# The product with tile numbers in a one-hot sort: from Pool to VectorE

**Profiler page.** The page is one execution under the profiler, slowest core; times in us unless marked ns, Lnnn a source line. Parts: engine busy times, 40 slices in busy tenths (PEclk is TensorE's granted clock), DMA queues, the critical chain, the costliest instruction groups (busy, mean ns, idle before and its releaser), DMA issues.

```text
span 1104.8 us, 25756 instructions
## 1 busy us (share of the span) xinstructions
PE 913.9 (83%) x7798; PEld 682.6 (62%) x7798; DVE 783.8 (71%) x3866; ACT 549.2 (50%) x1342; POOL 597.4 (54%) x742
## 2 busy tenths in 40 slices
PE   7736999999935888888888888888884389999996
PEld 7724888888713555565555555656552268888885
DVE  5595666666656788887888888888874855556553
ACT  5432334333312667776677666776663323334332
POOL 4045666666432556665655556656331566667662
PEclk9999999999955999999999999999996589999998
DMA  9074111111085334444343333444300611111110
GB/s 279 1 157 106 44 43 47 45 44 44 28 206 136 104 99 104 117 110 109 104 106 98 105 91 100 115 117 103 103 3 1 157 43 43 43 40 48 43 42 18
DMA packets 77867, 92.40 MB, mean 84 GB/s; under 512 B 9284, under 2 KB 68364, under 8 KB 72488
## 3 DMA queue, kind: packets, MB, share of 16 engines
q1 hardware_dynamic: 69160, 73.62, 25.7%
q0 software_dynamic: 8576, 17.13, 5.7%
HBM read 58.74 MB, written 30.08 MB: 80 GB/s over the span
## 4 chain that ended last, share of the span: by engine, by line
PE 54%; DVE 23%; ACT 10%; DMA 6%; issue 5%; POOL 1%; SPq 1%; POOLq 0%; ACTq 0%; DVEq 0%
PE bank L1416 11%; DVE bank L1183 10%; PE bank L1370 6%; PE bank L1372 6%; PE bank L1371 5%; PE bank L1381 5%; ACT prob L857 4%; DMA q_stack<-negmaxT 4%; PE bank L1440 3%; DVE k_stack L1064 3%; DVE maxs L1183 2%; PE bank L1502 2%; PE bank L1321 2%; PE bank L1486 2%; PE bank L1445 2%
## 5 line engine op out<-in xcount | busy, mean ns | idle before, releaser
L1183 DVE CUSTOM_DVE_ANT_0 bank<-bank,mask_qk 128x256 f32<-128x256 f32 (+1 forms) x1024 | 330.8, 388 | 81.0 <-PE bank L1465 76.0
L658 POOL TENSOR_SCALAR_AFFINE_SELECT prob<-prob 128x512 f32<-128x512 f32 x256 | 158.4, 635 | 201.5 <-ACT prob L857 201.3
L857 ACT ACTIVATE prob<-bank 128x512 f32<-128x512 f32 x384 | 219.2, 606 | 39.9 <-PE bank L1481 25.9
L1149 DVE SCALAR_TENSOR_TENSOR ffn_space<-ffn_space,prob,bank 128x256 f32<-128x256 f32 x268 | 116.9, 477 | 143.9 <-ACT ffn_space L766 140.9
L762 ACT COPY ffn_space<-bank 128x256 f32<-128x256 f32 x268 | 86.7, 376 | 247.4 <-PE bank L1381 247.4
L600 POOL DMA_INDIRECT prob<-token_rows,ids x134 | 137.9, 1029 | 47.4 <-issue 43.7
L1416 PE MATMUL bank<-down_s,ffn_space 128*128 x1072 | 151.5, 284 | 1.3 <-ACT ffn_space L762 1.3
L1416 PEld LDWEIGHTS bank<-down_s,ffn_space 128*128 128x128 f32 x1072 | 129.9, 191 | 24.3 <-issue 22.5
L1183 DVE DVE_READ_ACCUMULATOR2_ANT maxs<- 128x1 f32 x1024 | 142.1, 139 | 0.0
L1481 PE MATMUL bank<-q_stack,k_stack 98*128 98x256 bf16 x512 | 98.5, 274 | 11.8 <-DMA q_stack<-negmaxT 11.4
L1465 PE MATMUL bank<-k_stack,q_stack 96*128 96x256 bf16 x512 | 95.9, 280 | 11.8 <-DMA k_stack<-qk_parts 9.2
(11 more groups left out here) (179 smaller groups left out, 1831.5 us busy)
## 6 DMA issues: line engine op xcount, KB each, us to landing
q_stack<-qk_parts SPq DMA_DIRECT2D x32, 576.0 KB
k_stack<-qk_parts SPq DMA_DIRECT2D x96, 192.0 KB
qk_parts<-ffn_space SPq DMA_DIRECT2D x64, 192.0 KB, 2.3
token_rows<-rows SPq DMA_DIRECT2D x16, 528.0 KB, 8.5
rows<-x SPq DMA_DIRECT2D x8, 520.0 KB, 7.2
rows<-in_x SPq DMA_DIRECT2D x8, 512.0 KB, 7.2
prob<-token_rows,ids POOLq DMA_INDIRECT x134, 2.6
x<-norm_space,ids POOLq DMA_INDIRECT x67, 2.3
```

The lines of the kernel that those rows point to most:

```text
L658: g.affine_select(out=some, in_=some, compare_op=ALU.is_ge, fill=0.0, base=0, pattern=[[0, 4], [1, P]], channel_multiplier=-1).then_inc(pr ...
L857: s_.activation(dst, src[:, :], ACT.Exp).then_inc(st_free, 1)
L1149: ins = v_.scalar_tensor_tensor(hid[:, w, h], silu[:, w, h], slot_rows[:, u, W0 + e:W0 + e + 1], UP[w][:, h], ALU.mult, ALU.mult)
L1183: ins = v_.tensor_tensor_reduce(src[:, j * keys:(j + 1) * keys], src[:, j * keys:(j + 1) * keys], mask_qk[:, 0:keys], 1.0, LEAST, ALU.add, ...
```

**Timings so far.**

- median of 3 runs: 1110.02 us (1108.95 to 1111.51)
- the profiled execution's own time: 1106.53 us
- its span in the profile: 1104.8 us
- TensorE (PE) busy: 913.9 us, 83%
- VectorE (DVE) busy: 783.8 us, 71%
- Pool busy: 597.4 us, 54%
- ScalarE (ACT) busy: 549.2 us, 50%
- mean granted clock of TensorE: 0.951

**Computes.**

```python
def ffn(x):
    macro = sigmoid(x @ macro_w)                         # (tokens, 4)
    mv, mi = top_k_normalized(macro, 1)                  # one group for each token
    uv, ui = top_k_normalized(sigmoid(einsum('td,gde->tge', x, micro_w)), 2)
    w = (one_hot(mi) * mv)[:, :, None] * scattered(uv, ui)   # (tokens, 4, 2)
    h = silu(einsum('td,edf->tef', x, gate_w)) * einsum('td,edf->tef', x, up_w)
    return einsum('te,tef,efd->td', w, h, down_w)

x = x + 0.5 * ffn(layernorm(x))
x = x + attention(layernorm(x))      # 16 heads of 8 channels, softmax in blocks of 64
x = x + 0.5 * ffn(layernorm(x))
```

**Patch.** VectorE's `hot`, which issues the two comparisons of a step, issues the product with the tile numbers behind them, after a wait for the slot comparison's semaphore. Pool's `sort` is gone. Pool's FFN has a wait ahead of its memset: for the last product of attention, since the memset writes a buffer that attention reads.

```diff
@@ -576,19 +576,6 @@
                     if i == 2:
                         fill_sources(2 * i + 2)
 
-            def sort(r):
-
-                def numbers(i, w):
-                    step_ = HOTS * i + w
-                    wait_apart(pool, inv_slot, r * STEPS + step_ + 1)
-                    g.tensor_tensor(slot_num[:, w, 1, :, :], slot_hot[:, w, :, :],
-                                    tile_no[:, bass.ds(INV * step_, INV)].unsqueeze(1).to_broadcast([P, SLOTS, INV]),
-                                    ALU.mult).then_inc(inv_tile, 1)
-
-                for i in range(0, STEPS // HOTS):
-                    for w in range(HOTS):
-                        numbers(i, w)
-
             def ffn(r):
                 last = (SLOTS - HEAD) // RING
 
@@ -610,6 +597,7 @@
                     fetch(i + (u + AHEAD) // RING, (u + AHEAD) % RING)
 
                 pool.wait_ge(weights_lo, 1)
+                wait(pool, pv_done, 4 * BATCH * r)
                 step(g.memset(slot_rows[:, :, :], 0.0))
                 pool.wait_ge(inv_ids, r + 1)
                 pool.wait_ge(rows_out, 16 * 8 * (r + 1))
@@ -691,11 +679,9 @@
                 attention_loop(pool, iteration)
 
             router()
-            sort(0)
             ffn(0)
             ones_of_values()
             attention()
-            sort(1)
             ffn(1)
 
 
@@ -1064,6 +1050,10 @@
                         v_.tensor_tensor(hot_[:, w, :, :], iota[:, 0:width, :],
                                          where_[:, bass.ds(INV * step_, INV)].unsqueeze(1).to_broadcast(
                                              [P, width, INV]), ALU.is_equal).then_inc(ready, 1)
+                    dve.wait_ge(inv_slot, r * STEPS + step_ + 1)
+                    v_.tensor_tensor(slot_num[:, w, 1, :, :], slot_hot[:, w, :, :],
+                                     tile_no[:, INV * step_:INV * (step_ + 1)].unsqueeze(1).to_broadcast(
+                                         [P, SLOTS, INV]), ALU.mult).then_inc(inv_tile, 1)
 
                 for w in range(HOTS):
                     hot(0, w)
```

**Estimate beforehand.** The prediction took VectorE to set the pace in each of the two sorts. Its terms summed as 1110.0 - 5.8 + 0.6 - 1.4 + 0.7 = 1104.1 us, range 1101.5 to 1107.0.

**After the run.** Faster: a run takes 0.8% less time than it did.

| | before | after |
|---|---|---|
| median of 7 runs each | 1110.02 us (1107.92 to 1114.40) | 1101.79 us (1098.47 to 1103.97) |
| ratio, 95% interval | | 0.992 (0.9899 to 0.9941) |
| the profiled execution's own time | 1106.53 us | 1099.99 us |
| its span | 1104.8 us | 1098.2 us |
| VectorE busy, instructions | 783.8 us, 3866 | 775.2 us, 3898 |

The kernel became faster by 8.2 us by the medians; the interval of the ratio is 6.5 to 11.2 us. Behind the change L1050 is the line of the two comparisons, L1054 that of the product on VectorE, L1068 makes `slot_group`, L1076 the list `ids`, and L601 is the memset.

What follows compares the result with a forecast made beforehand.

Steps and rivals of the forecast that it cites:

- the price of 0.7 us for Pool's memset at its new place: Ahead of or beside each sort's first operations, the memset may hold VectorE up: +0.7 us in all.
- The main cause: In the sorts' steps, Pool's multiplication already lies on VectorE's path; taking it away saves 0.18 us a step, 5.8 us.
- The step: One sort step on VectorE: 0.23 + 0.34 + 0.23 = 0.80 us instead of 0.98, over 32 steps 5.8 us less.
- the semaphore ahead of the product: Wait before VectorE's product in each step: 0.02 us allowed, +0.6 us in all.
- The operations behind the last step: VectorE's small operations behind each sort's steps, overlapped by Pool's memset: 0.7 us less per sort with Pool silent, 1.4 us.
- the two engines evidently take turns: VectorE's first comparison and Pool's multiplication in a step alternate; the comparison took 298 ns with Pool idle, median 722.
- ScalarE and TensorE would follow: In a sort step both engines have slack and should keep up with the shorter step; no time was added.
- the four terms as forecast: Whole kernel: steps -5.8 us, semaphore +0.6, operations behind the last step -1.4, memset at its new place +0.7.

**Why the prediction had the main cause right and the gain 2.3 us short.**

The kernel took 1101.79 us, 8.2 us less than before; forecast were 1104.1 us, 5.9 us less. The median lies 0.3 us inside the lower edge of the range of 1101.5 to 1107.0 us, and 0.992, the ratio measured (0.9899 to 0.9941), times 1110.02 is 1101.1 us, just below it. The step that failed in kind is the price of 0.7 us for Pool's memset at its new place: it cost nothing. The rest of the miss is one of size, most of it in the length of a step.

The main cause, as forecast: in the kernel before, Pool's multiplication lay on VectorE's path though no wait showed it. VectorE's first comparison was issued while Pool multiplied and ended only behind it, so that it took 0.72 us where 0.29 are its own. With the product on VectorE a step of the sort takes 0.75 us and not 0.98, and the 32 steps give 6.4 us (the first step of each sort had taken 0.55 us only). That it was Pool's reading and not a wait for data is shown by three runs of the changed kernel with one more operation on Pool in each step, for a result that nobody uses: a product of constants made the step 1.19 us and the kernel 1114.25 us, a copy 0.96 and 1107.61 us, and a memset, which reads nothing and lasts 0.54 us, left the step at 0.75 us and the kernel at 1100.49 us. By the traces 7.2 of the 8.2 us come from taking the product off Pool (6.4 in the steps, 0.8 in the operation right behind them) and 1.0 us from moving the memset.

Point by point:

- The step. Forecast was 0.80 us, and 0.02 us more for the semaphore ahead of the product: 5.2 us less in 32 steps. Measured are 0.75 us and 6.4 us less. Both comparison and product start the next operation 0.21 us behind them, not 0.23: the overlap of neighbours is 0.08 us, not 0.07, and the median comparison lasts 289 ns, where the first of a sort, from which the forecast was made, lasts about 300. The semaphore costs nothing: the product starts 0.33 us behind the 512 comparison, 0.08 us ahead of its end. By the step alone the miss is 0.07 us, 2.2 us in 32 steps (0.6 of it the allowance for the semaphore); that the term missed by 1.2 us only is luck. The forecast saved 0.18 us in all 32 steps, from 0.98 us each; but sixteen steps took 15.26 us before and not 15.68, since the first step of a sort, with Pool still idle, took 0.55 us. So 0.8 us of the forecast's gain were not there to be had.
- What the product costs VectorE: shown by issuing it twice in the changed kernel, which made the step 0.96 us, 0.21 us more, and the kernel 1106.67 us.
- The operations behind the last step, up to the list of ids. Forecast was 0.7 us less per sort for Pool's silence; measured are 0.90 (2.92 us before, 2.02 after), 1.8 us in all. Two causes of different kinds lie in it. With the memset alone moved ahead of the sort in the kernel before, 0.51 us of it came: the operation that writes `slot_group` fell from 0.73 to 0.20 us, and the kernel took 1108.01 beside 1109.74 us. The other 0.39 us is the first operation behind the steps, which had waited for Pool's last product: 0.62 us before and 0.24 us after.
- The memset at its new place. Forecast was up to 0.7 us of delay for VectorE; it cost nothing. This is the step that failed in kind, and not only in size: "the two engines evidently take turns" was read off one pair of operations, a Pool product and a comparison, and used for a memset beside any operation. In the first sort of the kernel after, the memset runs beside the product that scales the logits and beside their maximum (L991):

```profile
51.78 0.95 DVE L975 TENSOR_TENSOR logits<-logits,rows 128x768 f32<-128x768 f32 x1
51.93 1.42 POOL L601 MEMSET prob<- 128x1584 f32 x1 [12.00 <-DVE gate_lo L965]
52.77 0.42 DVE L991 TENSOR_REDUCE r_max<-logits 128x64 f32<-128x256 f32 x1
```

  In the kernel before, without it, the same operations have the same durations and starts:

```profile
51.79 0.95 DVE L989 TENSOR_TENSOR logits<-logits,rows 128x768 f32<-128x768 f32 x1
52.77 0.42 DVE L1005 TENSOR_REDUCE r_max<-logits 128x64 f32<-128x256 f32 x1
```

  Set beside the bf16 steps, the memset didn't lengthen them either; the kernel took 1102.07 us.
- That ScalarE and TensorE would follow held: at 0.75 us a step neither sets the pace, since one more product on VectorE lengthened the step by its full 0.21 us.

The sum of the terms as the traces have them is -6.4 - 1.8 + 0 = -8.2 us, inside the 6.5 to 11.2 us that the interval of the ratio allows; the four terms as forecast were -5.8, +0.6, -1.4 and +0.7, and each of them was off to the same side.

**What to carry to other kernels.**

A long duration of a VectorE instruction can be a wait for Pool that no row of waits shows: compare the shortest and the median duration of one form, and look whether the long ones end a fixed time behind a Pool operation. Then the work of Pool already costs VectorE time, and moving it to VectorE is a gain if VectorE does it in less (here 0.21 us for the 0.44 us by which a Pool product of 0.68 us had lengthened a step). Before moving or fearing a Pool operation, ask what it reads and what runs beside it on VectorE: a memset beside operations with two inputs was free, a copy or a product wasn't, and one operation with a single tensor as input did wait for a memset.

**What the runs showed of the hardware.**

- VectorE's bf16 operation with two tensors in SBUF as inputs waited for a Pool product (0.72 us and not 0.29) and for a Pool copy (0.49 us), not for a memset of 0.54 or 1.42 us. Beside the product and the copy only that operation was lengthened which was issued while Pool's ran; the 512 comparison, already under way, kept its 0.41 us.
- One operation did wait for a memset of 1.47 us: the one that scales `slot_f` and writes it as integers, with one tensor as input. In the kernel before it was issued at 880.39 us beside a memset that ran from 879.60 to 881.07, and ended at 881.12; it took 0.73 us, and 0.20 us without the memset. The two operations with two inputs just ahead of it took 0.29 us each beside the same memset, and the same in the kernel after without it. In the kernel before they are (count, duration ns min/median/max):

```profile
L1076 DVE SCALAR_TENSOR_TENSOR slot_f<-slot_row,base,slot_f x4: 287/288/290, 83.2 to 880.1; 128x67 f32<-128x67 f32 x4
```

  The Trainium skill, "SBUF — State Buffer", section "Who interferes with whom", lists `tensor_scalar` among the operations that can enter a mode with two ports, and says that VectorE in such a mode contends with GpSimd; the trace agrees, with these 0.73 and 0.20 us.
- The next limit of the sort is near. In the profiled execution of the kernel after with a memset for nobody on Pool in each step, the chain of waits (start us, us, what) no longer went through the steps but through the store of the rows to HBM, for which the first fetch waits too:

```profile
72.85 9.43 DMA token_rows<-rows
82.28 0.02 issue
```

  The store landed at 82.28 us, and VectorE's last operation for `ids` started at 81.40 us and took 0.23; in the second sort the two were 879.73 and 879.46 us. By this one trace a sort that is shorter by another microsecond would gain little unless its store started earlier too; that wasn't tried.
